# A per-subject linear layer and its norm, staged by blocks of 512 tokens instead of groups of 128

## The edit

A block of 512 tokens (16 sequences) becomes the unit of the subject stage, and its loops are written out with constants. The tokens are read by TensorE where they lie, and the one-hot rows of a block are made by VectorE just ahead of it. The ids and the bias are loaded in the first stage of the kernel. The ring of weights holds two blocks. The copies of a block are shared out 4 by DMA, 6 by GpSimd, 4 by ScalarE and 2 by VectorE (the first block 3, 3, 5 and 5). VectorE copies a block out of PSUM, ScalarE squares that copy and VectorE sums it. Two smaller parts: the first stage's input buffer lies in `k_f`, and the clearing of `comb_t` in the stage after the second attention moves from GpSimd to ScalarE, a block at a time.

```diff
-            x_in = sb(ph, "x_in", [P, 2, GPB, C])
+            x_in = k_f[:, 2 * GROUPS * S:2 * GROUPS * S + 2 * BLK].rearrange("p (r g c) -> p r g c", r=2, c=C)
...
+                sp.dma_start(subject[:], ...).then_inc(ld_subject, 16)      # end of the first stage's loads
+                sp.dma_start(subject_w[:], ...).then_inc(ld_subject, 16)
+                sp.dma_start(bias[:], ins["L1_cond_bias"]).then_inc(ld_subject, 16)
...
+            first = dict(dve=(0, 4, 8, 12, 14), act=(1, 5, 9, 13, 15), pool=(2, 6, 10), dma=(3, 7, 11))
+            later = dict(dve=(0, 8), act=(1, 4, 9, 12), pool=(2, 5, 6, 10, 13, 14), dma=(3, 7, 11, 15))
...
+            def fetch(eng, copy, blk, who, signal, by=1):
+                after(eng, e_y, blk - 1)
+                for s in share(who, blk):
+                    at = blk * SPB + s
+                    which = eng.value_load(subject[0:1, at:at + 1], min_val=0, max_val=SUBJ - 1)
+                    copy(w_st[:, blk % 2, s, :], w_subj_t[:, bass.ds(which, 1), :].rearrange("p a o -> p (a o)")).then_inc(signal, by)
...
+            # TensorE, block t - 1, and the transposes of block t - 3
+                        pe.wait_ge(e_is, blk + 1)
+                        after(pe, e_yc, blk - 1)
+                        for g in range(GPB):
+                            pe.matmul(y_ps[blk % 2][:, g * P:(g + 1) * P], is_st[:, blk % 2, g * P:(g + 1) * P], bias[:],
+                                      start=(g == 0), stop=False, skip_group_check=True)
+                        pe.wait_ge(e_w_act, fetched("act", blk))       # and e_w_dve, e_w_pool, e_w_dma
+                        for g in range(GPB):
+                            for s in range(SEQ):
+                                at = blk * BLK + g * P + S * s
+                                ins_ = pe.matmul(y_ps[blk % 2][32 * s:32 * s + 32, g * P:(g + 1) * P], x_f[:, at:at + S],
+                                                 w_st[:, blk % 2, SEQ * g + s, :], start=False, stop=True, skip_group_check=True)
+                        ins_.then_inc(e_y, 1)
...
+            # ScalarE, in step t: root of block t - 2, fetch of t, square of t - 1, copy of t - 3
+                        act.activation(junk[:, blk % 2, :], y_t[:, blk % 3, :], ACT.Square).then_inc(e_sq, 1)
...
+            # VectorE, in step t: sums of t - 2, rows and fetch of t, copy of t - 1, norm of t - 2, copy of t - 3
+                        v.tensor_reduce(sq[:, blk % 2, 0, :], by_group(junk[:, blk % 2, :]), AX_X, ALU.add).then_inc(e_sum, 1)
...
+                        v.tensor_scalar(is_st[:, t % 2, :].rearrange("p (s q) -> p s q", q=S), ids, rank[:, 0:1], None,
+                                        ALU.is_equal).then_inc(e_is, 1)
+                        fetch(v, v.tensor_copy, t, "dve", e_w_dve)
...
+                        v.wait_ge(e_y, blk + 1)
+                        after(v, e_yt, blk - 2)
+                        v.tensor_copy(y_t[:, blk % 3, :], y_ps[blk % 2][:]).then_inc(e_yc, 1)
...
-                pool.memset(comb_t[:], 0.0)
...
+                        act.activation(comb_t[:, at], con[:, 0:BLK], ACT.Copy, scale=0.0)
```

More of the change, by code:

```diff
@@ L203, in build @@
         pick = sb(top, "pick", [P, E // 2, P], BF16)
+        subject = sb(top, "subject", [1, B], I32)
+        subject_w = sb(top, "subject_w", [SUBJ, B], I32)
+        subject_f = sb(top, "subject_f", [SUBJ, B])
+        rank = sb(top, "rank", [SUBJ, 1])
+        bias = sb(top, "bias", [SUBJ, C])
+        ld_subject = sem("ld_subject")
         layer0 = top.enter_context(ExitStack())
@@ L290, in _ @@
                     sp.dma_start(dst, src).then_inc(ld_late, 16)
+                sp.dma_start(subject[:], ins["itok_B_0_7"].rearrange("(a b) -> a b", a=1)).then_inc(ld_subject, 16)
+                sp.dma_start(subject_w[:], ins["itok_B_0_7"].partition_broadcast(SUBJ)).then_inc(ld_subject, 16)
+                sp.dma_start(bias[:], ins["L1_cond_bias"]).then_inc(ld_subject, 16)
             @block.gpsimd
@@ L297, in _ @@
                 pool.memset(pooled_p[:], 0.0).then_inc(cleared, 1)
+                pool.iota(rank[:], [[0, 1]], base=0, channel_multiplier=1, allow_small_or_imprecise_dtypes=True).then_inc(cleared, 1)
             @block.tensor
@@ L403, in _ @@
                 v.tensor_scalar(wu[:], wu[:], ln2[:, 0:1], None, ALU.mult)
-                v.wait_ge(cleared, 4)
+                v.wait_ge(cleared, 5)
         with ExitStack() as ph:
@@ L519, in _ @@
             def _(eng):
+                pool.wait_ge(ld_subject, 48)
+                pool.tensor_copy(subject_f[:], subject_w[:])
                 pool.memset(k_x[:], 0.0).then_inc(d_zero, 1)
@@ L701, in build @@
         similar.close()
-        def block_of(i, j, lag):
-            return 2 * i + (j - lag) // GPB
         W = 4 * P
@@ L933, in build @@
         yn_f = sb(layer1, "yn_f", [P, TOK])
-        E_FETCH, E_MAP, E_NORM, E_TURN, E_OUT = 2, 3, 4, 5, 6
+        E_MAP, E_NORM, E_TURN = 1, 2, 3
         with ExitStack() as ph:
[L940 to L945, removed]
-            is_st = sb(ph, "is_st", [SUBJ, 2, BLK])
[L947 to L951, removed]
+            w_st = sb(ph, "w_st", [P, 2, SPB, C])
+            is_st = sb(ph, "is_st", [SUBJ, 2, BLK])
+            y_t = sb(ph, "y_t", [P, 3, BLK])
+            yn_t = sb(ph, "yn_t", [P, 2, BLK])
+            junk = sb(ph, "junk", [P, 2, BLK])
@@ L952, in build @@
             sq = sb(ph, "sq", [P, 2, 3, GPB])
-            y_ps = [ps(ph, f"y_ps{r}", [P, BLK]) for r in range(4)]
+            y_ps = [ps(ph, f"y_ps{r}", [P, BLK]) for r in range(2)]
             yt_ps = [ps(ph, f"yt_ps{r}", [P, BLK]) for r in range(2)]
             nt_ps = [ps(ph, f"nt_ps{r}", [P, BLK]) for r in range(2)]
-            e_ld, e_x, e_is = sem("e_ld"), [sem("e_x0"), sem("e_x1")], [sem("e_is0"), sem("e_is1")]
-            e_ready, e_w_act, e_w_dve, e_w_pool, e_y, e_yc, e_sq, e_ms, e_rt, e_inv, e_yn = (
-                sem(n) for n in ("e_ready", "e_w_act", "e_w_dve", "e_w_pool", "e_y", "e_yc", "e_sq", "e_ms", "e_rt", "e_inv", "e_yn"))
@@ L959, in build @@
-            e_w_dma = [sem(f"e_w_dma{r}") for r in range(4)]
-            e_yt, e_nt, e_ytc, e_ntc, e_bias = (sem(n) for n in ("e_yt", "e_nt", "e_ytc", "e_ntc", "e_bias"))
-            block = ph.enter_context(nc.Block())
[L963 to L967, removed]
+            (e_w_act, e_w_dve, e_w_pool, e_is, e_y, e_yc, e_sq, e_sum, e_ms, e_rt, e_inv, e_yn, e_yt, e_nt, e_ytc, e_ntc) = (
+                sem(n) for n in ("e_w_act", "e_w_dve", "e_w_pool", "e_is", "e_y", "e_yc", "e_sq", "e_sum", "e_ms", "e_rt", "e_inv",
+                                 "e_yn", "e_yt", "e_nt", "e_ytc", "e_ntc"))
@@ new lines, in build, with share, fetched @@
+            e_w_dma = [sem(f"e_w_dma{r}") for r in range(2)]
+            block = ph.enter_context(nc.Block())
+            first = dict(dve=(0, 4, 8, 12, 14), act=(1, 5, 9, 13, 15), pool=(2, 6, 10), dma=(3, 7, 11))
+            later = dict(dve=(0, 8), act=(1, 4, 9, 12), pool=(2, 5, 6, 10, 13, 14), dma=(3, 7, 11, 15))
+            def share(who, blk):
+                return (later if blk else first)[who]
+            def fetched(who, blk):
+                return sum(len(share(who, b)) for b in range(blk + 1))
@@ new lines, in fetch, with tokens @@
+            def fetch(eng, copy, blk, who, signal, by=1):
[4 more added lines that the diff above has]
+                    copy(w_st[:, blk % 2, s, :], w_subj_t[:, bass.ds(which, 1), :].rearrange("p a o -> p (a o)")).then_inc(signal, by)
+            def tokens(blk):
+                return slice(blk * BLK, (blk + 1) * BLK)
@@ L969, in _, with by_group @@
+            def by_group(a):
+                return a.rearrange("p (g c) -> p g c", g=GPB)
             @block.sync
             def _(sp):
[L971 to L985, removed]
+                for blk in range(NBLK):
+                    fetch(sp, sp.dma_start, blk, "dma", e_w_dma[blk % 2], 16)
@@ L987, in _ @@
             @block.gpsimd
             def _(eng):
[L989 to L993, removed]
+                for blk in range(NBLK):
+                    fetch(pool, pool.tensor_copy, blk, "pool", e_w_pool)
@@ L995, in _ @@
             @block.tensor
             def _(pe):
[L997 to L1022, removed]
-                        ins_.then_inc(e_y, 1)
[L1024 to L1028, removed]
@@ new lines, in _ @@
+                for t in range(NBLK + E_TURN):
+                    if 0 <= t - E_MAP < NBLK:
+                        blk = t - E_MAP
+                        pe.wait_ge(e_is, blk + 1)
[4 more added lines that the diff above has]
+                        pe.wait_ge(e_w_act, fetched("act", blk))
+                        pe.wait_ge(e_w_dve, fetched("dve", blk))
+                        pe.wait_ge(e_w_pool, fetched("pool", blk))
+                        pe.wait_ge(e_w_dma[blk % 2], 16 * sum(len(share("dma", b)) for b in range(blk % 2, blk + 1, 2)))
+                        for g in range(GPB):
```

(96 more changed lines are left out.)

## The program it belongs to

```python
def _L1_cond_ref(x, subject_id, weight, bias):
    W = weight[subject_id]                 # 8 matrices of 128x128, one id per sequence
    b = bias[subject_id]
    y = jnp.einsum('bnh,boh->bno', x, W) + b[:, None, :]
    return y
...
def _rmsnorm(x, w):
    rms = jnp.sqrt(jnp.mean(x * x, axis=-1, keepdims=True) + EPS)
    return w * (x / rms)
...
x = x + _L0_ffn_ref(_L0_cond_ref(x, ...), ...)
x = x + _L1_ffn_ref(_L1_cond_ref(x, itok_B_0_7, ...), ...)   # begins with _rmsnorm, then attention, then experts
```

## The kernel as it stood

| what | value |
|---|---|
| time, median of 3 runs | 681.74 us (677.15 to 681.95) |
| the profiled execution | 678.48 us, span 676.6 us |
| TensorE matmul busy, whole span | 530.8 us (78%) |
| VectorE busy | 413.8 us (61%) |
| ScalarE busy | 251.8 us (37%) |
| GpSimd busy | 187.3 us (28%) |
| granted TensorE clock, mean of the span | 0.863 |
| first matmul of the subject stage | 234.2 us |

### One profiled run, no edit

The page is one execution under the profiler, slowest core; times in us unless marked ns, Lnnn a source line. Parts: engine busy times, 40 slices in busy tenths (PEclk is TensorE's granted clock), DMA queues, the critical chain, the costliest instruction groups (busy, mean ns, idle before and its releaser), DMA issues. The chain is left out here.

```text
span 676.6 us, 21631 instructions
## 1 busy us (share of the span) xinstructions
PE 530.8 (78%) x9061; PEld 297.5 (44%) x9067; DVE 413.8 (61%) x683; ACT 251.8 (37%) x495; POOL 187.3 (28%) x172
## 2 busy tenths in 40 slices
PE   4669932799887389978888989898663728999996
PEld 2167611366555246543454555555441204444442
DVE  4454781799987234442764757656446576677675
ACT  2443413476756144423533442443212311222221
POOL 2015000244444111112663664556427000000000
PEclk9868976889998755558999989989987968999999
DMA  5702101011110022200000000000000000001001
GB/s 171 165 19 76 32 12 21 15 24 26 26 18 3 24 84 68 68 17 1 3 4 4 4 4 4 4 3 4 5 3 1 0 0 0 16 16 32 16 16 31
DMA packets 42873, 17.60 MB, mean 26 GB/s; under 512 B 22210, under 2 KB 41427, under 8 KB 42787
## 3 DMA queue, kind: packets, MB, share of 16 engines
q1 hardware_dynamic: 41538, 14.81, 8.4%
q10 hardware_dynamic: 1248, 1.51, 0.7%
HBM read 7.79 MB, written 2.10 MB: 15 GB/s over the span
## 5 line engine op out<-in xcount | busy, mean ns | idle before, releaser
L1299 POOL TENSOR_TENSOR f_rows<-f_rows,f_stat 128x1024 f32<-128x1024 f32 x32 | 61.2, 1913 | 66.4 <-DVE f_stat L1351 35.0
L852 POOL TENSOR_TENSOR d_rows<-d_rows,d_stat 128x1024 f32<-128x1024 f32 (+1 forms) x24 | 39.0, 1624 | 59.1 <-DVE d_stat L912 59.0
L1650 ACT ACTIVATE tanh<-g_ps 128x512 f32<-128x512 f32 x36 | 21.5, 597 | 77.4 <-PE g_ps L1612 68.0
L1663 DVE SCALAR_TENSOR_TENSOR gated<-tanh,g_ps 128x512 f32<-128x512 f32 x36 | 24.8, 688 | 25.3 <-ACT tanh L1650 25.3
L1226 PE MATMUL f_o_ps<-f_prob,lat_v 128*32 128x64 f32 x2048 | 34.7, 224 | 6.3 <-issue 4.9
L1226 PEld LDWEIGHTS f_o_ps<-f_prob,lat_v 128*32 128x32 f32 x2048 | 31.0, 112 | 19.2 <-issue 14.7
L1356 DVE STREAM_TRANSPOSE f_rows<-f_s_ps 128x1024 f32<-128x1024 f32 x16 | 19.9, 1246 | 28.0 <-PE f_s_ps L1211 28.0
L1149 PE MATMUL q_ps<-yn_f,wq_rope 128*128 128x512 f32 x64 | 35.3, 655 | 0.7 <-ACT k_l L1272 0.6
L918 DVE TENSOR_REDUCE d_stat<-d_s_ps 128x32 f32<-128x1024 f32 (+1 forms) x24 | 25.0, 1043 | 17.3 <-PE d_s_ps L782 17.0
L1634 PE MATMUL dn_ps<-hidden,wd 128*128 128x512 f32 x64 | 33.2, 600 | 1.3 <-DVE hidden L1676 1.1
L1612 PE MATMUL g_ps<-yn_f,wg 128*128 128x512 f32 x64 | 33.2, 601 | 1.3 <-PEq L1466 1.3
(11 more groups left out here) (273 smaller groups left out, 1196.8 us busy)
## 6 DMA issues: line engine op xcount, KB each, us to landing
x_in<-in_x_dram SPq DMA_DIRECT2D x8, 256.0 KB, 2.9
x_st<-in_x_dram SPq DMA_DIRECT2D x8, 256.0 KB, 2.8
k_x<-k_f SPq DMA_DIRECT2D x128, 16.0 KB
x_st<-x_f SPq DMA_DIRECT2D x8, 256.0 KB, 2.3
w_st<-w_subj_t SPq DMA_DIRECT2D x32, 64.0 KB, 1.8
out_dram<-total_t SPq DMA_DIRECT2D x8, 256.0 KB, 2.2
con<-shape_constants_dram ACTq DMA_DIRECT2D x1, 797.0 KB, 7.6
wq<-in_L_ffn_Wq_dram ACTq DMA_DIRECT2D x1, 512.0 KB, 6.5
```

Source lines behind the costliest of these rows:

```text
L852: pool.tensor_tensor(by_key(n), by_key(n), per_head(n, 2), ALU.mult).then_inc(d_scaled, 1)
L1299: return pool.tensor_tensor(r, r, stat[:, n % 3, which, :].unsqueeze(2).to_broadcast([P, PAIR * H1, S]), op)
L1663: v.scalar_tensor_tensor(out=gated[:, 0, :], in0=tanh[:, m % 2, :], scalar=1.0, in1=g_ps[m % 2][:], op0=ALU.add, op1=ALU.mult).then_inc(h_ ...
```

## Timing with the edit

The kernel now needs 4.0% less time.

The changed kernel takes 652.39 us (median of 4 runs, 650.36 to 654.04), the kernel before 679.62 us in the same series: a ratio of 0.9598, 95% interval 0.954 to 0.9656, or 27.2 us less by the medians.

A forecast was written before the change was run, and what follows sets the result against it. TensorE was taken to bound the 72.7 us subject stage; block, start, tail and clearing terms made it about 66 us at the low clock, 52 if lifted. Leaning to the latter, minus 18 us, it predicted 663 us, range 652 to 674.

The forecast's parts named there:

- the padding: Subject stage: TensorE's 14.56 us busy of 15.00 overstates its work; each 128-token bias and weights piece has handshakes around it.
- The handshakes: Subject stage, TensorE: a handshake on either side of each bias and weights piece; the change removes three of four.
- The clock: Subject stage, TensorE: denser work lifts the clock for most of the stage, about 52 us against 66 if low.
- The block price at the low clock: TensorE per block of 512: four bias products at 0.53, four weight pieces about 0.6, eight transposes at 0.27: 6.7 us.
- The pace of the other engines: Per block: six GpSimd fetches make 4.2 us; VectorE's four passes and small operations come near 5 us with waits.
- The way to lose: Subject stage: with two weight buffers, copying and multiplying alternate, 9 us or more a block, kernel about 690 us.
- The start of the stage: Ahead of the blocks: ids, comparison and token copy leave the path; first weight product starts about 6 us earlier.
- The tail: End of subject stage, mean square to transposes: grows by about 2 us because whole blocks pass through it.
- The clearing of the table: The cleared table that moves to ScalarE, stage after the second attention: priced at 0 to 2 us.

## Review

### Why the prediction was right, and which terms were off

The forecast was 663 us, 652 to 674, faster; 652.39 us is faster and lies 0.4 us inside the range's lower end, less than its runs differ by (650.36 to 654.04), so that it falls inside at all is luck. The outline was right: TensorE was the bound although its busy share was padded, less padding shortened the block, the clock rose, and then another engine set the pace. What the padding was made of and which engine came next were wrong, and the gain of about 19 us was sized too small against 27: the subject stage lost 24.8 us where the forecast had 18.

**The main cause** is that TensorE sends a block's bias products and weights products four and four instead of one and one. With only that order put back, all else as in the changed kernel, the subject stage took 64.0 us instead of 47.9 and the kernel 668.71 us; the stage was 72.7 before. So 16.1 of the 24.8 us that the stage lost hang on the order. A pair costs 1.31 us in alternation, where a packed block at the same low clock shows 2.14 us for four bias products and 1.87 for the weights of four groups, 1.00 a pair. The Trainium skill, "TensorEngine Tiling (Array Packing)", section Key Properties, says that changing the tiling mode drains TensorE; the run agrees, at about 0.3 us a pair at the low clock, but no row here shows the drain itself, so the reason for the price is not shown by the runs.

**The handshakes** are the step that failed. The prediction took the padding to be the waits on either side of each piece, of which three in four go. Waits that are already met cost nothing that shows: with the kernel before's 28 a block put into the changed kernel, the stage took 48.1 us, and a block's bias and weights products took 2.07 and 1.93 us at the low clock as without them. The kernel before says the same: where it found its waits met, a pair took 1.30 us (236.91 to 238.21), against 1.31 in the alternating kernel without them. Waits that were not met did cost, but little: between the first and the last weights product TensorE stood idle for 3.6 of 58.2 us in the kernel before, 2.4 of them in one wait for a weight copy by DMA, and for 0.25 of 51.0 us in the alternating one. What cost time was the change from one kind of product to the other.

**The clock.** The forecast leaned to the clock rising for most of the stage. It averaged 0.71 of full speed, against 0.51 before; between its levels of 0.50 and 1.00 that is the high one for about two fifths of the time, an estimate, so the lean went too far. In the alternating kernel TensorE reads as busy for 50.74 of 50.99 us and the clock is 0.50 throughout; with the same products sent packed it reached 1.00. Per block the time went from 7.13 us alternating to 5.96 packed and wholly at the low clock (a block of the kernel with a fifth copy by DMA), and to 4.79 as the changed kernel ran; the last step needs the high clock in part of the blocks. No run held the clock at one level, so the split of 1.2 and 1.2 us is read from blocks, not tested.

**The block price at the low clock** was set at 6.7 us and measured 5.96: the bias products were about right (2.1 against 2.19 us), the weights too dear (2.4 against 1.87), and so were the transposes (2.2 against 1.90).

**The pace of the other engines** was put near 5 us, by VectorE. The size was close and the engine wrong: it is the queue of weight copies by DMA. Reading an id and issuing its copy takes that queue 1.19 us, four a block make 4.78, and the period was 4.79 on average. The last block waited 2.02 us for the queue's copy, and three more of the seven periods ended in such a wait; the other three ended with TensorE's own work. With a fifth copy a block the period became 5.99 us and the kernel took 659.45 us. The prediction priced GpSimd's copies and left out the queue's.

**The way to lose**, copying and multiplying in alternation at 9 us a block, did not come: copies ran a block ahead, and the DMA queue issued at its own 1.19 us from first to last.

**The start of the stage** was to come 6 us earlier; the first weights product came 3.6 us earlier (9.9 to 6.3 us after the stage ahead). Ids, comparison and token copy did leave the path, but the first product now needs sixteen weight copies instead of four, and TensorE stood 4.26 us before it. The last copy to land was the DMA queue's third, issued at 228.9 and landed 2.4 us later, just ahead of the product at 231.41; GpSimd, to which the trace puts this wait down, had finished its three by 228.0. **The tail** was to grow by 2 us and grew by 1.8.

**The clearing of the table** was priced at 0 to 2 us of cost and is a gain: the stage in which it stands went from 42.1 to 39.9 us, and to 42.9 with the clearing put back on GpSimd. VectorE's four small operations there, 0.87 us alone, end only with GpSimd's four additions, and the 3.5 us of clearing had stood ahead of those. With the clearing put back the four took 8.72 us, and each ended with one addition of 2.31 us. The Trainium skill, "SBUF — State Buffer", section Who interferes with whom, has VectorE, in its two-port modes, and GpSimd share one pair of ports that one of them holds for a whole instruction; the 8.72 us agree, though no row shows the mode.

**What stays open.** The alternating kernel is still 8.7 us shorter in this stage than the kernel before. Of that, 3.7 us lie ahead of the first product; the rest is the difference of 7.2 us less in the products and 2.2 us more behind them. Of the 7.2 us the traces show some 3.4 as time in which TensorE no longer stands idle, and some 3.8 as the transposes of two more blocks, 1.9 us each, that now stand behind the last weights product instead of ahead of it. No run took these apart.

### What to carry to other kernels

Where TensorE reads nearly 100% busy at half the clock, look at the order of its products before counting it as full: grouping products of one shape, four and four, gave 16 us of 64 here, with the same work and the same waits. Then price every server of the next block by its own serial rate, a DMA queue that reads an id before each copy among them, since the slowest sets the new period. And where GpSimd and VectorE work in one stage, look at what stands ahead of GpSimd's long operations: it can delay VectorE's short ones by as much, as 3.5 us of clearing did to the four scalings here.

### What the runs showed of the hardware that was not expected

- Waits already met cost nothing that shows beside products that are running: with 28 a block the products of a block took 2.07 and 1.93 us, without them 2.07 and 1.94, and the stage 48.1 us against 47.9.
- The clock stayed at 0.50 through 51 us in which TensorE showed 50.74 us busy in alternation, and read 1.00 in a stretch of the packed products where it showed 3.89 of 5.00 us.
- Four operations of VectorE on 128x128 took 8.72 us beside GpSimd's additions and 0.87 us without them.
